# Prologue of a fused transformer half: keys, identities and first queries in front, second-tile queries and value products behind two row scores

**Profile.** One profiled execution on the slowest core, in us unless ns is written; L12 is line 12 of the kernel. 1 busy time (PEld: TensorE's weight loads), 2 busy tenths in 40 slices (PEclk: granted clock), 3 DMA queues, 4 the chain that ended last, 5 costly groups with the idle time before them and its releaser, 6 DMA issues.

```text
span 56.0 us, 1466 instructions; the slowest of 8 cores (55.1 to 56.0 us)
## 1 busy us (share of the span) xinstructions
PE 47.5 (85%) x543; PEld 34.9 (62%) x543; DVE 38.8 (69%) x125; ACT 29.6 (53%) x69; POOL 25.1 (45%) x55
## 2 busy tenths in 40 slices
PE   4999659897999999799999999999999794967300
PEld 2336439665767777465789999999998551613000
DVE  2815479989898095772496877679878866889850
ACT  0823387953199469707699775407388304324000
POOL 5953670019988897808152730000291032362600
PEclk9999999999999999999999999999999999999955
DMA  0697999998100000000000000000000000000011
GB/s 0 85 312 148 228 203 310 316 345 287 52 12 0 0 0 0 12 0 0 0 12 0 6 0 6 0 12 0 0 6 0 0 0 0 0 0 0 0 47 47
DMA packets 1591, 3.42 MB, mean 61 GB/s; under 512 B 176, under 2 KB 1200, under 8 KB 1328
## 3 DMA queue, kind: packets, MB, share of 16 engines
q1 hardware_dynamic: 1296, 3.05, 20.5%
q10 hardware_dynamic: 288, 0.28, 1.7%
HBM read 3.20 MB, written 0.13 MB: 59 GB/s over the span
## 4 chain that ended last, share of the span: by engine, by line
PE 58%; DVE 16%; DMA 9%; issue 5%; ACT 5%; POOL 2%; ACTq 1%; POOLq 0%; DVEq 0%
PE ps L1091 11%; DMA first_sb<-w_first 9%; PE ps L1027 9%; PE ps L958 4%; PE ps L961 4%; PE ps L1073 4%; PE ps L995 3%; PE ps L1074 3%; PE ps L1075 3%; DVE acc L784 3%; PE ps L1000 2%; PE ps L1128 2%; DVE inv_sum L734 2%; DVE kdiag L681 2%; DVE k_st L666 2%
## 5 line engine op out<-in xcount | busy, mean ns | idle before, releaser
L364 POOL TENSOR_TENSOR rstd<-var_e,half_neg 128x1 f32<-128x1 f32 (+1 forms) x7 | 4.1, 583 | 15.9 <-DVE var_e L647 15.9
L1150 PE MATMUL ps<-const-float32-0.0 128*128 128x512 bf16 x24 | 7.9, 473 | 0.8 <-PEq L1225 0.8
L1091 PE MATMUL ps<-w_sb,h_sb 128*128 128x128 f32 x64 | 8.4, 279 | 0.0
L551 ACT ACTIVATE probs<-ps 128x512 f32<-128x512 f32 x10 | 5.6, 596 | 4.7 <-PE ps L1000 4.6
L1091 PEld LDWEIGHTS ps<-w_sb,h_sb 128*128 128x128 f32 x64 | 7.6, 192 | 0.2 <-issue 0.2
L712 DVE TENSOR_REDUCE neg_max<-ps 128x4 f16<-128x616 f32 x8 | 6.3, 803 | 0.8 <-PE ps L961 0.7
L784 DVE SCALAR_TENSOR_TENSOR acc<-ps,wx,acc 128x128 f32<-128x128 f32 x14 | 4.9, 351 | 1.5 <-PE ps L1091 1.0
L576 ACT ACTIVATE h_sb<-ps 128x512 f32<-128x512 f32 x8 | 4.6, 590 | 2.2 <-PE ps L1075 2.1
L1073 PE MATMUL ps<-xn_hi,w_hi 128*128 128x128 f16 x32 | 5.7, 219 | 0.0
L1075 PE MATMUL ps<-xn_hi,w_lo 128*128 128x128 f16 x32 | 5.7, 219 | 0.0
L1074 PE MATMUL ps<-xn_lo,w_hi 128*128 128x128 f16 x32 | 5.7, 219 | 0.0
(11 more groups left out here) (193 smaller groups left out, 111.7 us busy)
## 6 DMA issues: line engine op xcount, KB each, us to landing
w_sb<-w SPq DMA_DIRECT2D x2, 1024.0 KB, 10.5
rest_sb<-w_rest SPq DMA_DIRECT2D x1, 263.5 KB, 6.4
ctxw_sb<-w_ctx SPq DMA_DIRECT2D x1, 193.0 KB, 5.6
mask_sb<-mask SPq DMA_DIRECT2D x1, 154.0 KB, 5.1
ctx_wk_sb<-ctx_wk ACTq DMA_DIRECT2D x1, 148.5 KB, 3.4
x_sb<-x SPq DMA_DIRECT2D x1, 128.0 KB, 3.2
first_sb<-w_first ACTq DMA_DIRECT2D x1, 128.0 KB, 5.3
out<-x SPq DMA_DIRECT2D x2, 64.0 KB, 1.6
```

What stands on the lines that cost most here:

```text
L551: nc.scalar.activation(probs[:, s, u, :], bank(SCB + n % 2), ACT.Exp).then_inc(probs_ready, 1)
L1091: last = nc.tensor.matmul(down_place(s, e), h_sb[:, s, 2 * e + c, :], w2_sb[:, 2 * e + c, :], start=(c == 0), stop=(c == 1))
L1150: nc.tensor.matmul(bank(idle), zero.broadcast_to([P, P]), zero.broadcast_to([P, 4 * P]), start=True, stop=True)
```

**Starting point.**

- Time, median of 3 runs: 57.77 us (57.66 to 59.15)
- Profiled execution: 57.81 us, span of its slowest core 56.0 us (cores 55.1 to 56.0)
- Granted TensorE clock, mean of each core: 0.976 to 1.0
- PE busy: 47.5 us (85%)
- DVE busy: 38.8 us (69%)
- ACT busy: 29.6 us (53%)
- POOL busy: 25.1 us (45%)
- Chain that ended last, by engine: PE 58%, DVE 16%, DMA 9%, issue 5%, ACT 5%

**Computes.**

```
x = x + tanh(g_xattn[0]) * L0_xattn(layernorm(x), ctx, ctx, mask, Wq, Wk, Wv, Wu, bu)
x = x + tanh(g_ffn[0])   * L0_ffn(layernorm(x), Wg, W1, W2)
x = x + tanh(g_xattn[1]) * L1_xattn(layernorm(x), ctx, Wq, bq, Wk, bk, Wv, bv, Wr, br)
x = x + tanh(g_ffn[1])   * L1_ffn(layernorm(x), kernel, scales, bias)
# first attention
q = einsum('bsd,hdk->bhsk', query, Wq) / scale;  k = einsum('bsd,hdk->bhsk', key, Wk) / scale
v = einsum('bsd,hdk->bhsk', value, Wv)
attn = softmax(where(mask == 0, -1e9, q @ k.T));  out = concat_heads(attn @ v) @ Wu + bu
# second attention: Khat = cos(K @ Wr + br); softmax(Q @ Khat.T) @ V
```

**Modification.** The orders of PE, DVE and ACT change. On ACT the identities and the key copy go ahead of the query weights, the fourth key block ahead of the first query copy, and the second tile's transposed copy and the values go behind `kc`. On DVE the second tile's normalization goes behind the first query part, and the three key blocks ahead of it. On PE `kc` goes ahead of the queries, the second tile's transpose behind the first row score, the value products and the second tile's queries behind the second. The part of the queries for groups 2 and 3 of tile 0 goes to bank 4 (beside the values) instead of bank 3; so the second row score no longer waits for it, the third does, and the value products wait until it is read.

```diff
--- before.py
+++ after.py
@@ -211,7 +211,7 @@
         ps = stack.enter_context(nc.psum_tensor("ps", [P, 8, 512], F32))
         ROWB, VB, SCB, QB, AVB, TB, UPB, DOWNB = 0, 4, 4, (5, 6), (6, 3), 7, 0, (7, 6)
 
-        QPART = {(0, 0): (0, NG // 2, QB[0]), (0, 1): (NG // 2, NG, 3), (1, 0): (0, NG, QB[1])}
+        QPART = {(0, 0): (0, NG // 2, QB[0]), (0, 1): (NG // 2, NG, VB), (1, 0): (0, NG, QB[1])}
         TURNB = (6, 3)
         L1B, S1B, P1B = (4, 3), (5, 0), (2, 1)
         LASTB, TAILB = 1, 2
@@ -286,7 +286,7 @@
 
         ORDER = {
             "tensor": listed("""
-                warm:7:9 kx xn0_t vx xn0_t:1 q q:0:1 q:1 row kc row:0:1 z cen max row:0:2 row:0:3 sc sc:0:1 row:1
+                warm:7:9 kx xn0_t kc q q:0:1 row xn0_t:1 row:0:1 vx q:1 z cen max row:0:2 row:0:3 sc sc:0:1 row:1
                 av max:0:1 row:1:1 row:1:2 sc:0:2 av:0:1 row:1:3 max:1 sc:0:3 sc:0:4 av:0:2 av:0:3 av:0:4 sc:1
                 sc:1:1 max:1:1 proj av:1 sc:1:2 sc:1:3 av:1:1 sc:1:4 xn1_t av:1:2 av:1:3 av:1:4 up up:0:1 wqk
                 proj:1 gate v1 up:0:2 down up:0:3 xn1_t:1 down:0:1 gate:1 up:1 down:0:2 down:0:3 up:1:1 up:1:2 x2_t
@@ -294,14 +294,14 @@
                 warm:7:6 y1 xq:1 warm:7:4 y1:1
                 """),
             "vector": listed("""
-                norm0 mask rq xn0 xn0:1 k_rows k_dve k_dve:0:1 q k_dve:0:2 vr q:0:1 row row:0:1 q:1 max row:0:2
+                norm0 mask rq xn0 k_rows k_dve k_dve:0:1 k_dve:0:2 q xn0:1 q:0:1 row row:0:1 vr q:1 max row:0:2
                 scales row:0:3 row:1 max:0:1 row:1:1 max:1 row:1:2 row:1:3 attn max:1:1 proj norm1 xn1 xn1_t w_fp8
                 attn:1 proj:1 norm1:1 gate xn1:1 pick xn1_t:1 down down:0:1 down:0:2 gate:1 down:0:3 pick:1 norm2
                 down:1 s1 down:1:1 down:1:2 down:1:3 norm2:1 p1_t o1 s1:1 norm3 p1_r:1 xn3 peak p1_t:1 o1:1 norm3:1
                 xq xn3:1 peak:1 xq:1 x4 ys:1 yb:1 x4:1
                 """),
             "scalar": listed("""
-                wk wq idents kx xn0_t xn0_t:1 vhi q k_act:0:3 q:0:1 q:1 kc gates z cen sc sc:0:1 w_up w_up:0:1
+                wk idents kx wq xn0_t k_act:0:3 q q:0:1 kc xn0_t:1 vhi q:1 gates z cen sc sc:0:1 w_up w_up:0:1
                 sc:0:2 sc:0:3 sc:0:4 w_up:0:2 sc:1 sc:1:1 sc:1:2 sc:1:3 xn1_t sc:1:4 khat w_up:0:3 up up:0:1 wqk
                 gate v1 up:0:2 xn1_t:1 up:0:3 up:1 gate:1 up:1:1 x2_t up:1:2 up:1:3 s1 p1_t x2_t:1 s1:1 p1_t:1 xu
                 xq ys xq:1
@@ -893,6 +893,7 @@
 
             def values(*_):
                 pe.wait_ge(first_in, 16)
+                pe.wait_ge(q_ready[0], 2)
                 nc.tensor.matmul(ps[:, VB, 0:P], ctx_sb[:, 0:T0], w_a("wv0"), start=True, stop=True)
                 for g in range(NG):
                     last = nc.tensor.matmul(ps[ROWS * g:ROWS * g + ROWS, VB, P:2 * P], ctx_wk_sb[:, T0:T0 + ROWS],
@@ -941,9 +942,10 @@
 
             def row_scores(s, g):
 
-                if g <= 1:
-
-                    pe.wait_ge(q_ready[s], g + 1 if s == 0 else 1)
+                if g == 0:
+                    pe.wait_ge(q_ready[s], 1)
+                if s == 0 and g == NG // 2:
+                    pe.wait_ge(q_ready[s], 2)
                 if g == 0:
                     pe.wait_ge(bias_ready, s + 1)
                 if s == 0 and g == 0:
```

**Estimate beforehand.** Bound by a chain to the first row scores, then by TensorE; the 0.75 us start gain is paid back and the maxima's transpose comes 0.95 us later: 57.77 + 0.95, less a little for late weight transfers, 58.6 us (57.4 to 59.3).

**After the run.** The kernel now needs 2.8% more time.

The changed kernel takes 59.31 us (median of 4 runs, 59.07 to 59.35) beside 57.72 us for the kernel before (median of 4), measured beside it; the ratio is 1.0284 with a 95% interval of 1.0247 to 1.0322. It is slower by about 1.6 us. The profiled span of the slowest core grew from 56.0 to 57.5 us.

A forecast was written before the change was run, and what follows sets the result against it.

The forecast's parts named there:

- The first row score at 10.0 us, 0.75 us sooner: Start of the chain: key copy starts at about 6.5 us, bringing the first row score from 10.75 to 10.0 us.
- 2.9 us of TensorE work behind the first row score: TensorE from 10.0 to about 12.9 us: two row scores, second tile's transpose, values and four of eight query groups.
- Then the query copy, the gates and z_k, and the transpose at about 14.3 us, 0.95 us later: ScalarE in order: query copy 0.5, gates 0.5, z_k 0.39 us; the row maxima's transpose moves from 13.34 to 14.3 us.
- Nothing takes the delay up: Behind the row maxima's transpose TensorE was busy 2.67 of 2.70, then 4.00 of 4.00 us, so the delay reaches the end.
- GpSimd's second mask bias some 1.2 us later, just in time: GpSimd's second mask bias, behind the gates, comes some 1.2 us later, just in time for the second tile's rows.
- The way to 57.3 us, z_k not being what ends the wait: Other outcome: ScalarE's copies overlap more, earlier row maxima feed TensorE, and part of the 0.75 us start gain is kept.
- Slower by over 2%: Outcome class for the whole kernel's time, given chance 0.32, beside 0.62 for within 2% and 0.06 for faster.

The follow-up runs named there:

- the front part without the move: Kernel before with identities, key copy and key blocks moved earlier, second tile's transpose, queries and values still ahead of the row scores: 57.58 us, ratio 1.0000.

**Why the prediction was wrong.**

The direction and the mechanism were right; two terms of the sum were mis-sized, and the time, forecast at 58.6 us (57.4 to 59.3), came out at 59.31 us, at the edge and just outside. The main cause of the slowdown is a wait on TensorE, which takes its steps in order: the transpose of the row maxima waits for z_k, ScalarE's copy of a product for the second attention out of the bank that the transpose writes. The change left z_k in ScalarE's line behind the copy of the second tile's queries and the gates, and put these queries on TensorE behind the first two row scores: from the first row score to that transpose it takes 4.48 us instead of 2.59 us on every core. With the gates alone moved ahead it was 4.06 us (58.76 us in time), with the gates and z_k both ahead of the second tile's queries 3.32 us (58.37 us). So 1.16 us of the 1.89 us are that line, and 0.73 us remain with the value products, the second tile's transpose and its queries behind the row scores.

- **"The first row score at 10.0 us, 0.75 us sooner": the step that failed.** It came at 10.37 us, 0.38 us sooner. The forecast let the key copy start at the end of the key products, 6.5 us, read from the one core whose weight transfer landed latest. But once the key copy waits for these products alone, the slowest core is another, whose products ended at 6.89 us, while the other cores had theirs done by 5.7 to 6.7 us. So the key copy started there at 6.98 us, 0.32 us sooner than before (7.30 us; the chain of waits counts it from 7.39); from its start to the first row score it took 3.39 us, close to the 3.5 us forecast. In a second profile of the changed kernel the latest products ended at 6.88 us. With the query weights put back ahead of the key copy, and all else as changed, the latest first row score was 10.30 us, no later: on the slowest core the earlier key copy gave nothing, as far as two executions show. From the spans of repeated runs the gain is smaller still: about 55.8 us before less 2.59 and 42.67 gives 10.5 us, about 57.5 us now less 4.48 and 42.67 gives 10.35 us.
- **"2.9 us of TensorE work behind the first row score": right.** It took 3.0 us (10.37 to 13.39 us).
- **"Then the query copy, the gates and z_k, and the transpose at about 14.3 us, 0.95 us later": right in kind, short in size.** From the first row score it is 4.48 us, not 4.3. The TensorE work took 0.1 us more than forecast and the query copy 0.60 us, not 0.5; the gates took a little less (0.42 us, not 0.5); and the forecast put the end of z_k and the start of the transpose at one time, though before already 0.15 us lay between them (13.19 and 13.34 us). The transpose came at 14.85 us, 1.51 us later: 0.37 us of the miss are the start and 0.18 us the stretch. Another 0.1 us is what the forecast took off its sum for cores whose weight transfer lands late (57.77 + 0.95 is 58.72, not 58.6).
- **"Nothing takes the delay up": right.** From the transpose to the end it was 42.67 us before and after on the middle core.
- **"GpSimd's second mask bias some 1.2 us later, just in time": right in kind, short in size.** It ended at 16.64 us, and the row scores that need it started at 16.84 us; it came 1.82 us later than before, not 1.2.
- **The way to 57.3 us, z_k not being what ends the wait: did not happen.** TensorE stood for 1.0 us at that transpose for z_k, though the row maxima had been ready since 12.62 us. That time lay outside the forecast's own range (from 57.4 us).
- **What stays open.** The new place of the second query part (bank 4) was not tried alone; the second row score starts 0.65 us behind the first now and 0.78 us before, and the value products, which wait for that part to be read (done at 10.96 us), start at 11.54 us with TensorE busy until then, so it is on no path that got longer. That z_k and the transpose share a bank was left as it is in every run; what another bank would give is not shown.
- **The chances.** "Slower by over 2%" had 0.32 and came true. With 0.95 us as the sum the 2% line (58.9 us) was 0.2 us away, less than the 0.37 us by which the start alone was off.

**What to carry to other kernels.**

When work is moved behind a milestone, follow also what is queued behind it on the other engines: here the 1.5 us of products that TensorE got in that stretch (0.11 + 0.58 + 1.10 us, less 0.26 for one that left it) cost 0.73 us, and the line of small ScalarE steps that the next in-order step waited for cost 1.16 us. Where eight cores race and the slowest is the metric, a start that is shortened by taking away one wait is bounded by the worst core of the next wait, so the term must be read from all cores, and over more than one execution, and not from the slowest core of the old kernel: the latest key products ended at 6.89 and 6.88 us in two profiles of the changed kernel, once because their weight loads were slow and once because a transfer landed late. And half of a reordering can be worth nothing alone: the front part without the move measured 1.000 times the kernel before.

**What the runs showed of the hardware.**

The key products, the same eight instructions, took from 1.31 to 2.23 us in wall time from core to core of one execution. The stretch of key products on cores 0 and 1 of the changed kernel (length, busy us of PE, PEld, DVE, ACT, POOL, granted clock, DMA share, GB/s):

```profile
4.50:7.00 2.50, 1.69 (x10) 1.30 (x10) 1.61 (x7) 1.44 (x4) 1.90 (x4) 1.00 0.63 110
```

```profile
4.50:7.00 2.50, 2.50 (x12) 2.34 (x11) 1.38 (x6) 0.53 (x4) 1.77 (x4) 1.00 0.74 171
```

The granted clock reads 1.00 on both, so this view does not tell the two apart; the durations do, 190 against 337 ns for a load. On other cores of the same execution the loads change from slow to fast within the eight (core 4: 337 down to 190 ns). The share of busy DMA engines, 0.63 against 0.74, does not explain it: in another execution of the same kernel a core took 186 to 190 ns for each load at a DMA share of 0.83. Before these products TensorE had done only the nine warming matmuls of 512 columns since 0.76 us, whose loads start 0.43 us apart in the trace of the kernel before, which is 512 columns at 1.2 GHz. That the slow loads are a matter of the clock is not shown but argued: I read them as the lower of the two clock levels, with the rise to 2.4 GHz coming at another moment on each core; no run here changed the warming to prove it. The Trainium skill, page "TensorE: Matmul & The Clock Gate", section "Wait — 56ns, not 53.3ns?", has 512-column matmuls 426.7 ns apart at 1.2 GHz, with which the 0.43 us agree. The same page of the Trainium skill, section "What's actually happening", says that the point of the rise varies with the phase in which a kernel starts; the spread of the key products over the cores agrees.
